# Second attention of a two-layer network: side work of a block moved one or two chunks back

### What is the reference?

```python
x = x + _L0_xattn_ref(_layernorm(x), ctx, ...)
x = x + _L0_ffn_ref(_layernorm(x), ...)
x = x + _L1_xattn_ref(_layernorm(x), ctx, ctx, ...)     # here
x = x + _L1_ffn_ref(_layernorm(x), ...)

def _L1_xattn_ref(query, key, value, ...):              # 16 heads of 16
    Qp = query @ Wq + bq
    K = _l2norm(key @ Wk + bk)
    V = value @ Wv + bv
    Q = _l2norm(Qp)
    ...                                                 # split in heads
    attn = jax.nn.softmax(einsum('bhqd,bhkd->bhqk', Q, K) * SCALE)
    out = einsum('bhqk,bhkd->bhqd', attn, V)
    ...                                                 # heads joined
    x = out @ Wo + bo + Qp
    mu, var = mean(x), mean((x - mu) ** 2)
    return (x - mu) / jnp.sqrt(var + LN_EPS) * ln_gamma + ln_beta
```

### What was edited?

In a block of the second attention, query products move from after chunks 0 and 1 to after 1 and 2, spreads from 1, 2, 3 to 3, 4, 5, the output projection from 5, 6 to 6, 7, and the x transposes from 7, 8 to 8, 9. The transposes of the queries stay at 4 and 5. ScalarE's squares, splits and normalization each move one chunk back. On VectorE the unit queries, the statistics and the shift now stand ahead of the first divide, and the third divide stands between the two splits.

```diff
@@ pe_block
                 pe_values(pe, n, c)
-                if n < LAST and c in (0, 1):
-                    pe_queries(pe, n + 1, c)
-                if n > 0 and c in (1, 2, 3):
-                    pe_spread(pe, n - 1, c - 1)
+                if n < LAST and c in (1, 2):
+                    pe_queries(pe, n + 1, c - 1)
+                if n > 0 and c in (3, 4, 5):
+                    pe_spread(pe, n - 1, c - 3)
                 if n < LAST and c in (4, 5):
                     pe_transpose_q(pe, n + 1, c - 4)
-                if n > 0 and c in (5, 6):
-                    pe_outputs(pe, n - 1, c - 5)
-                if n + 1 < LAST and c in (7, 8):
-                    pe_transpose_x(pe, n + 2, c - 7)
+                if n > 0 and c in (6, 7):
+                    pe_outputs(pe, n - 1, c - 6)
+                if n + 1 < LAST and c in (8, 9):
+                    pe_transpose_x(pe, n + 2, c - 8)
@@ act_block
-                if n < LAST and c in (1, 2):
-                    act_squares(act, n + 1, c - 1)
+                if n < LAST and c in (2, 3):
+                    act_squares(act, n + 1, c - 2)
                 if n > 1 and c in (2, 3):
                     act_last_norm(act, n - 2, c - 2)
                 if c == 4:
                     act_raw(act, n, 0)
-                if n < LAST and c in (4, 5):
-                    act_split(act, n + 1, 1, c - 4, qT[(n + 1) % 2])
-                if n + 1 < LAST and c in (5, 6):
-                    act_normalize(act, n + 2, c - 5)
-                if n + 1 < LAST and c in (7, 8):
-                    act_split(act, n + 2, 0, c - 7, xnT)
+                if n < LAST and c in (5, 6):
+                    act_split(act, n + 1, 1, c - 5, qT[(n + 1) % 2])
+                if n + 1 < LAST and c in (6, 7):
+                    act_normalize(act, n + 2, c - 6)
+                if n + 1 < LAST and c in (8, 9):
+                    act_split(act, n + 2, 0, c - 8, xnT)
@@ dve_block
                 dve_last_shift(dve, n - 2)
+            if nxt:
+                dve_unit_queries(dve, n + 1)
+            if nxt2:
+                dve_stats(dve, n + 2)
+            if nxt2:
+                dve_shift(dve, n + 2)
             if prv:
                 dve_divide(dve, n - 1, 0)
-            if nxt:
-                dve_unit_queries(dve, n + 1)
-            if prv:
                 dve_divide(dve, n - 1, 1)
-                dve_divide(dve, n - 1, 2)
-            if nxt2:
-                dve_stats(dve, n + 2)
             if nxt:
                 dve_split(dve, n + 1, 1, 0, qT[(n + 1) % 2])
+            if prv:
+                dve_divide(dve, n - 1, 2)
+            if nxt:
                 dve_split(dve, n + 1, 1, 1, qT[(n + 1) % 2])
-            if nxt2:
-                dve_shift(dve, n + 2)
             if prv:
                 dve_residual(dve, n - 1, 0)
```

### What does the profiler show before the change?

The page is one execution under the profiler, slowest core; times in us unless marked ns, Lnnn a source line. Parts: engine busy times, 40 slices in busy tenths (PEclk is TensorE's granted clock), DMA queues, the critical chain, the costliest instruction groups (busy, mean ns, idle before and its releaser), DMA issues. The chain is left out here.

```text
span 1481.2 us, 19261 instructions
## 1 busy us (share of the span) xinstructions
PE 1259.8 (85%) x6866; PEld 1031.8 (70%) x6866; DVE 798.3 (54%) x1645; ACT 566.6 (38%) x1343; POOL 379.2 (26%) x365
## 2 busy tenths in 40 slices
PE   5789889798884799999999999999558989989635
PEld 4778778687884688888888888888445545544323
DVE  5567666676555334344434434343443776674577
ACT  4445454464443133323232323322115444443143
POOL 2133223232220122222222132222221323251123
PEclk9799999899897699999999999999659999998655
DMA  6000000000006203030201203030200000000002
GB/s 223 1 1 2 1 0 0 0 0 0 0 1 167 86 1 86 1 86 0 85 30 56 72 14 86 1 87 1 53 1 0 1 0 1 0 1 1 0 23 94
DMA packets 26295, 46.71 MB, mean 32 GB/s; under 512 B 1230, under 2 KB 11198, under 8 KB 26238
## 3 DMA queue, kind: packets, MB, share of 16 engines
q1 hardware_dynamic: 26238, 45.97, 10.5%
HBM read 41.64 MB, written 4.33 MB: 31 GB/s over the span
## 5 line engine op out<-in xcount | busy, mean ns | idle before, releaser
L1032 DVE TENSOR_TENSOR hid<-py,gated 128x512 f32<-128x512 f32 x120 | 82.9, 691 | 292.0 <-POOL gated L978 259.3
L954 ACT ACTIVATE gated<-pg 128x512 f32<-128x512 f32 x120 | 71.7, 597 | 363.0 <-PE pg L915 363.0
L978 POOL TENSOR_TENSOR gated<-gated,weight_all 128x512 f32<-128x512 f32 x96 | 124.2, 1294 | 298.7 <-ACT gated L954 297.7
L926 PEld LDWEIGHTS acc<-w2T,hidT 128*128 128x128 f32 x1440 | 186.7, 190 | 16.9 <-DVE hidT L1041 7.4
L926 PE MATMUL acc<-w2T,hidT 128*128 128x256 f32 x1440 | 192.4, 284 | 2.3 <-DVE hidT L1041 1.9
L915 PE MATMUL py<-xnT,w1T 128*128 128x512 f32 x720 | 191.1, 401 | 0.0
L915 PE MATMUL pg<-xnT,w1T 128*128 128x512 f32 x720 | 188.0, 397 | 0.0
L915 PEld LDWEIGHTS pg<-xnT,w1T 128*128 128x128 f32 x720 | 136.7, 190 | 32.0
L333 POOL TENSOR_TENSOR prob<-prob,row_inv 128x462 f32<-128x462 f32 (+1 forms) x96 | 82.3, 873 | 254.1 <-DVE row_inv L495 254.1
L616 PE MATMUL score<-m,xnT 128*128 128x462 f32 (+1 forms) x576 | 143.0, 390 | 4.9 <-DVE u L508 3.9
L915 PEld LDWEIGHTS py<-xnT,w1T 128*128 128x128 f32 x720 | 128.7, 191 | 21.6
(11 more groups left out here) (237 smaller groups left out, 1895.7 us busy)
## 6 DMA issues: line engine op xcount, KB each, us to landing
weight_all<-weight_rows SPq DMA_DIRECT2D x16, 1024.0 KB, 9.5
weight_all<-weight_rows SPq DMA_DIRECT2D x16, 512.0 KB, 9.7
x_res<-in_x SPq DMA_DIRECT2D x1, 4096.0 KB, 17.2
out<-x_res SPq DMA_DIRECT2D x8, 512.0 KB, 2.6
w1s<-in_L_ffn_W SPq DMA_DIRECT2D x4, 512.0 KB, 7.6
w2s<-in_L_ffn_W SPq DMA_DIRECT2D x2, 768.0 KB, 11.3
wqs<-in_L_xattn_Wq SPq DMA_DIRECT2D x1, 1024.0 KB, 10.9
wos<-in_L_xattn_Wo SPq DMA_DIRECT2D x1, 1024.0 KB, 13.3
```

What stands on the lines that cost most here:

```text
L926: last = pe.matmul(acc[j // 2][:, (j % 2) * D:(j % 2 + 1) * D], hidT[c % 3][i][:, j * P:(j + 1) * P], g["w2T"][k][:, c, :], start=(c == 0 ...
L954: act.activation(gated[bank][:, :], pg[bank][:, :], ACT.Silu).then_inc(s["silu_done"], 1)
L978: gp.tensor_tensor(gated[bank][:, :], gated[bank][:, :], weight_all[:, c - SHARED, :], ALU.mult).then_inc(s["silu_weighted"], 1)
L1032: dve.tensor_tensor(hid[c % 3][:, :], py[bank][:, :], gated[bank][:, :], ALU.mult).then_inc(s["hid_done"], 1)
```

### How fast was the old version?

| | |
|---|---|
| median of 3 runs | 1481.49 us (1476.01 to 1488.44) |
| profiled execution | 1482.98 us, span 1481.2 us |
| busy in the span: PE / DVE / ACT / POOL | 1259.8 / 798.3 / 566.6 / 379.2 us |
| PE busy from 1150 to 1200 us, granted clock | 46.37 us, 0.97 |
| PE busy from 1200 to 1250 us, granted clock | 46.79 us, 0.93 |
| PE busy from 1250 to 1300 us, granted clock | 46.02 us, 0.90 |
| DVE busy in the same three stretches | 33.37, 35.57, 33.61 us |

### What was predicted before the run?

The prediction took TensorE to bound the second attention. Block terms of +26 (blocks 2 to 5), +4 (block 1), +1 (block 6) and -2 (block 7) made +29 us, giving 1510 us, range 1497 to 1523.

### What happened to the run time?

The kernel now needs 2.9% more time.

The changed kernel takes 1526.8 us, median of 10 runs (1511.1 to 1530.66), against 1478.77 us for the kernel before (1472.39 to 1488.44). The ratio is 1.029, 95% interval 1.0245 to 1.0341: slower. The profiled execution took 1527.24 us, with a span of 1525.5 us. Before, it ran from 1099.1 to 1404.2 us, 305.1 us.

A forecast was written before the change was run, and what follows sets the result against it.

The forecast's parts named there:

- The reciprocal would be done in time: Second attention: two more chunks before the first spread remove 12.6 us of waits and short query-eviction waits, some 2 us a block.
- TensorE would stand still for about 9 us before the second spread: TensorE reaches the second spread about 14 us into its block; VectorE's first divide ends at about 23.5 us.
- Blocks 2 to 5, forecast +26 us: Each block: about +9 us of new wait less 2 to 3 of removed waits, so +6 to +7.
- Block 1, forecast +4 us: Block 1 of the second attention loses only 4 us, having no earlier block's last normalization in the way.
- remains as before: TensorE's low clock for some microseconds behind the wait was claimed to be unchanged.
- Blocks 6 and 7, forecast +1 and -2 us: Block 6, without statistics and shift: +1; block 7, without queries, loses long waits but its tail begins later: -2.
- The sum: All blocks of the second attention together were claimed to add 29 us.
- The strongest way to the other side: Second attention: divide waited for under 2 us, the 12.6 us and low-clock stretches go; about 1468 us.

### Why the prediction had the direction and one of two waits right, and the sum too small

**The main cause.** In each block TensorE runs three spreads, matmuls that bring the inverted softmax sums of the block before to all rows, in the one bank `wide`; VectorE's divide frees it after each. VectorE's new order puts unit queries, statistics and shift, which hang on two powers computed on GpSimd, ahead of the first divide. With this order of VectorE alone put into the kernel before, the kernel took 1540.6 us, a ratio of 1.039, and TensorE waited 44.6 us for that divide. In the changed kernel it shows as 21.1 us in blocks 1, 3 and 5. In blocks 2, 4 and 6 a second late arrival covers it: the key tiles that GpSimd writes for a new batch, 24.2 us. With only the first two divides put back ahead, the ratio was 1.029, as in the changed kernel. With the key tiles moved ahead of the power as well, but the shift left ahead of the splits of the transposed queries, the kernel still had a ratio of 1.018, with 18.0 us of waits for the split behind the shift. With the shift back too, the ratio was 0.9915.

**The reciprocal would be done in time: right.** It was forecast that two more chunks ahead of the first spread hide the 3.34 us. In block 3 the first spread ran with no wait, and in blocks 1 to 7 only one short wait for the reciprocal was left, 1.3 us in block 7, where there had been 12.6 us. This gain shows in the time once divides, shift and key tiles are back: ratio 0.9915.

**TensorE would stand still for about 9 us before the second spread: right in kind, a little high.** TensorE was there 14.1 us after the block began, as forecast (block 3). The divide ended near 21.6 us instead of 23.5, and the wait was 7.6 us. The power of the query norms began at 13.1 us instead of 13.5. Clamp and unit queries took 0.17 and 1.14 us where 1.34 and 2.22 had been taken from a block in which GpSimd was writing key tiles, while the shift took 2.29 us where 1.01 had been taken.

**Blocks 2 to 5, forecast +26 us: about right, in two of them for another reason.** By the second group of output products of each block they lost 5.6, 5.8, 7.1 and 9.3 us, 27.8 in all. In blocks 2 and 4 TensorE did not wait for the divide but 7.9 and 8.3 us for the key tiles. The forecast had followed VectorE and ScalarE and missed that the power of the query norms also stands ahead of the key tiles on GpSimd, and that TensorE, rid of the spreads, asks for them 5.4 us earlier. With nothing but the key tiles moved ahead of the power, the wait for the divide rose to 38.3 us and the ratio stayed at 1.026. So the miss hardly moved the sum: one wait hid the other. That the sum came out here is luck in those two blocks.

**Block 1, forecast +4 us: the term that was too small.** From the first query product to the second group of output products of block 1 the time rose from 66.2 to 78.6 us, 12.4 more. The wait was 5.95 us. The forecast said that the low clock behind a wait "remains as before" and put it at nothing; but block 1 had run at the full clock before. The windows show it (PE, PEld, DVE, ACT and POOL busy, clock, DMA share, GB/s), before:

```profile
1160.00:1170.00 10.00, 9.65 (x42) 6.65 (x41) 6.22 (x19) 5.17 (x11) 8.68 (x7) 1.00 0.01 2
```

and after:

```profile
1156.00:1159.00 3.00, 3.00 (x8) 1.00 (x7) 1.36 (x6) 0.97 (x4) 1.01 (x1) 1.00 0.00 0
1159.00:1165.00 6.00, 0.20 (x1) 0.00 (x0) 4.53 (x10) 0.00 (x0) 4.12 (x4) 0.78 0.00 0
1165.00:1174.00 9.00, 8.85 (x18) 3.84 (x19) 2.27 (x5) 2.86 (x5) 4.39 (x3) 0.50 0.00 0
```

After the idle 6 us TensorE ran nine microseconds at 0.50 of its clock, that is 1.2 GHz instead of 2.4; by an estimate from these rows, that alone is 4.5 us of work done late. The 2 us that are left of the 12.4 may be the later place of the output products; no run shows that by itself.

**Blocks 6 and 7, forecast +1 and -2 us: +1.6 and +0.5.** In block 6 the removed waits were paid for by 8.0 us of waiting for key tiles, which the forecast did not have. Block 7's long wait for the reciprocal, 3.7 us, fell to 1.3, but the output products come a chunk (one step of scores, exponential and values) later in it, and the stage's end is the same: 28.2 us from the second output group of block 7 to the last one, before and after. The gain of 2 us did not come.

**The sum.** 12.4 + 27.8 + 1.6 + 0.5 is 42.3 us, where 29 had been forecast. Of the 13 us too few, 8.4 are block 1 with its wait and its lost clock, 2.5 are the gain in block 7 that did not come, 1.8 are blocks 2 to 5 and 0.6 is block 6. The median of 1526.8 us lies above the range, whose upper end was 1523. The step that failed is thus block 1, +4 us in the forecast and +12.4 us in the trace, and in it above all the low clock behind the new wait. The strongest way to the other side, that the divide would come in time and the kernel reach 1468 us, did not happen in the change. With divides, shift and key tiles put back, it did: 1458.9 us, ratio 0.9915, which on the 1481.49 us of the forecast is 1468.9 us. That this is so close is in part luck, as a gain of 13.8 us in blocks 2 to 5 stands against losses in blocks 1 and 7.

### What carries over to other kernels?

Moving work back on one engine to hide a latency is safe only as far as what follows it on every other engine moves with it. Before an operation is put ahead of another in an in-order queue, follow its whole chain of hand-overs and ask who waits for the operation behind it; here a round trip to another engine belonged behind the operation that frees a shared bank. Then look at the third engine as well: here an unchanged order on GpSimd became late twice over, because its input came later and its consumer came earlier. Where two late arrivals lie in the same block, repairing one uncovers the other, so they have to be repaired together before the original idea can be judged.

### What did the runs show of the hardware?

The shift is an operation on 128x4 values. In the changed kernel it took 0.17 to 2.31 us, and its length follows GpSimd: in block 3 of the changed kernel it ran from 1244.88 to 1247.17 us beside a GpSimd operation from 1244.81 to 1247.15 us. The Trainium skill, page "SBUF — State Buffer", section "Who interferes with whom", says that VectorE and GpSimd share a pair of ports under an exclusive lock. The trace agrees: the two end within 0.02 us of each other. In the kernel before, such a shift ran from 1232.76 to 1233.77 us, at the end of a GpSimd operation that ran from 1231.38 to 1233.74 us. The move of a tiny operation to just behind GpSimd's power thus made it 2.29 us long (median of the changed kernel) instead of 1.01 (median before).

TensorE's clock fell after short waits too, not only after long ones. In the kernel before, in block 4, a wait of 0.69 us for the query eviction and one of 1.56 us for the reciprocal ended 3.3 us apart. From 1252 to 1256 us the granted clock was then 0.57:

```profile
1244.00:1251.00 7.00, 5.08 (x30) 3.64 (x29) 6.77 (x12) 3.21 (x9) 1.21 (x2) 1.00 0.00 1
1252.00:1256.00 4.00, 4.00 (x7) 1.59 (x7) 2.78 (x3) 3.31 (x9) 3.17 (x3) 0.57 0.00 0
```

The first line is the stretch with the two waits, TensorE busy 5.08 of 7 us; the second is the work behind it. By an estimate from these rows, four microseconds at 0.57 of the speed lose 1.7 us, more than either wait. Not every block shows this: in block 1, with one wait of 1.06 us, the clock stayed at 1.00. In the kernel with divides, shift and key tiles put back, block 4 had waits of 0.84 and 1.45 us, which ended 7.7 us apart, and the granted clock was 1.00 over the whole of 1150 to 1300 us. So a block gains more than the 1.56 us of the wait that goes: in that kernel block 4, taken from the block before's second group of output products to its own, was 1.8 us shorter than before the change, and blocks 3 and 5 were 4.4 us shorter each.
